# Local attention with the probabilities divided first and the values as stationary operand

## The chip, the cores and the metric

The kernel runs on one core of one Trainium2 chip, as one launch. The metric is the device time of that launch in microseconds, the median of three runs. The core has five engines that run side by side, each with an instruction queue that it works off in order: TensorE (PE, with its weight loads shown apart as PEld), VectorE (DVE), ScalarE (ACT), GpSimd (POOL) and SyncE (SP), which issues most of the transfers. They wait for each other by semaphores.

## The reference, cut to what matters

A sequence of blocks works on an input of 16 sequences of 256 tokens with 128 features: a causal attention, a block of four routed feed-forwards with a small attention, a gated scan, and last a stack of six layers, each a local attention and a gated feed-forward. The change touches the stack alone. In a layer every token attends, in each of 16 heads of 64 features, to the keys of its own window of 32 tokens and of the window before:

```python
qkv = x @ Wqkv
q = l2norm(q) * qs                       # k likewise
q = q * cos * scale + rotate_half(q) * sin * scale
sim = einsum('bhwie,bhwje->bhwij', bq, bk2) * QK_SCALE      # 32 queries, 64 keys
sim = where(mask, -finfo(sim.dtype).max, sim)
attn = softmax(sim, -1)
out = einsum('bhwij,bhwje->bhwie', attn, bv2)
x = x + out.reshape(b, n, INNER) @ Wo    # the input of each half is shifted by a token in half its features
x = x + ffn_layer(x)                     # layer norm, a * gelu(gate), down
```

All of it is in float32.

## The kernel before, in words

`local_attention_layers` (from line 1930) works in tiles of 128 tokens, two for each sequence, so 32 a layer and 192 in all. The stream X stays on the chip, with features on the partitions. One tile passes through these steps, each a small function of one engine:

- POOL copies the shifted input (`shifted_input`) and splits it into a high and a low part (`split_input`); PE makes queries, keys and values by three products each with the split weights (`product`, line 2201); ACT squares them, DVE multiplies with the rotary tables (`rotated`, line 2715) and sums the squares (line 2725); POOL adds the parts (line 2632) and scales to unit length (line 2642); PE turns q and k (`turn`, line 2245), ACT copies them out (QT, KT). ACT copies the values to V, and SP spreads them over windows with transfers (VW, lines 2138 to 2142).
- `scores` (line 2287): 64 products, 8 pairs of heads by 2 heads of the pair (odd) by 4 windows; QT is stationary (64 rows, 32 columns), 64 keys stream. A float32 product is done in two passes, so the trace has 128 weight loads and 128 passes for it.
- DVE: `row_maxima` (line 2743), `centred_scores` (line 2752). ACT: `exponentials` (line 2488), which writes P with the two heads of a pair side by side. DVE: `denominators` (lines 2760 and 2762), the sums over the keys and their reciprocals.
- `probabilities_turned`: PE turns P in eight 128 x 128 pieces, ACT copies them to PT (line 2504).
- `attend` (line 2320): 64 products again; a block of PT (64 rows, 32 columns) is stationary, 64 columns of the values stream. The result has tokens on the partitions: the four windows are four groups of 32 partitions, and the two heads of a pair lie in two banks.
- `normalised_attention` (line 2770): DVE multiplies the result by the reciprocal sums into On. `attention_turned`: PE turns On in eight pieces, ACT copies them to OT (`take_attention_turned`, line 2511), with features on the partitions.
- `project` (line 2348), the sum with X (`add_attention`, line 2778), the layer norm over several steps, and the gated feed-forward (`hidden_up`, `hidden_gate`, `gate`, `gated`, `down`, `add_feed_forward`).

PSUM has four pairs of banks, each shared by several steps; waits keep them apart. Attend and the turned q and P share pair 0; scores, the turned attention, the projection and the mean share pair 1.

The order of the work is written out by hand: each engine has a function `slot(tile)`, which names its steps in order, each with the number of tiles by which it lags (`tile(7)` is the tile seven before the newest). A slot is one tile's worth of work of eight tiles in flight. PE runs `run_flat`: four sequences unrolled, one loop over all sequences of all layers (two slots a turn), and four unrolled at the end. The other engines run `run`: for each layer four sequences unrolled and a loop over the other twelve, within a loop over the layers.

At the first tile of a layer come extra steps, done where `t.first` holds: DVE splits the six parts of the projection weights (`split_weights`, lines 2697 to 2701) and builds the rotary tables; SP waits until the last tile of the layer before is through a step and then asks for that step's weights (`slot` of SP: W_whole, Wo, W1g, vecs_n with W1a, vecs_g, W2, vecs_a). SP takes the spreading of the values in the same queue.

## Time and profile before

| | us |
|---|---|
| median of three runs | 4534.37 (4529.07 to 4538.18) |
| profiled execution, its own time | 4538.7 |
| its span, first to last instruction | 4536.9 |
| TensorE busy | 4005.1 (88%) |
| VectorE busy | 3494.5 (77%) |
| ScalarE busy | 3351.9 (74%) |
| GpSimd busy | 2754.6 (61%) |

The six layers begin near 1300 us and end near 4507 us; the rest is the blocks before and a final norm. The busy time of TensorE counts overlapping passes once, and their ends are modelled, so the distance from one start to the next says more than a duration. A releaser in square brackets is what ended the engine's idle time just before an instruction.

### The profile page before, as it was taken

Reading aid. Unit: us, or ns where it says so; the run is one execution under the profiler, and the core shown is the slowest. Engines: PE = TensorE matmul, PEld = TensorE weight load, DVE = VectorE, ACT = ScalarE, POOL = GpSimd, SP = SyncE. Lnnn points to the kernel's source line nnn. Section 1 sums busy time; section 2 is a strip of 40 time slices with the busy share of each in tenths; the row PEclk is TensorE's granted clock in tenths of the full one; section 3 lists DMA queues with packets and bytes.
Section 4 is the critical chain, followed back from the end, with each engine's and each line's share of the span. In section 5 each row is a group of like instructions: output and inputs, shape, how many; then the busy total and the mean of one; then the engine's idle time right before and its main releaser. Section 6 shows DMA issues by size and latency. Waiting matters only on the chain. (4 is left out here: it accounts for less than half of the span.)

```text
span 4536.9 us, 190857 instructions
## 1 busy us (share of the span) xinstructions
PE 4005.1 (88%) x73408; PEld 3315.6 (73%) x73409; DVE 3494.5 (77%) x6502; ACT 3351.9 (74%) x6191; POOL 2754.6 (61%) x3196
## 2 busy tenths in 40 slices
PE   6888766983678999999999999899998999899997
PEld 3444433761556888888888888788887888788886
DVE  5666466444367899889988899889988899889994
ACT  5767512551337899889988999789987999789995
POOL 3323146353227777677766777677776777677772
PEclk8999887996779999999999999999999999999999
DMA  4000042532202111211112111221112211121111
GB/s 159 1 0 0 0 126 84 200 94 83 85 22 71 46 44 49 59 50 44 49 41 66 48 45 45 59 54 45 44 46 60 53 44 46 47 62 48 45 45 39
DMA packets 141881, 254.98 MB, mean 56 GB/s; under 512 B 34032, under 2 KB 57072, under 8 KB 137072
## 3 DMA queue, kind: packets, MB, share of 16 engines
q1 hardware_dynamic: 133520, 235.31, 18.1%
q0 software_dynamic: 8192, 17.84, 1.3%
q8 instruction: 54, 0.88, 0.1%
q14 instruction: 115, 0.94, 0.1%
HBM read 70.58 MB, written 44.04 MB: 25 GB/s over the span
## 5 line engine op out<-in xcount | busy, mean ns | idle before, releaser
L2632 POOL TENSOR_TENSOR d_rc<-d_rc,d_rs 128x512 f32<-128x512 f32 x768 | 966.8, 1280 | 358.2 <-DVE d_rs L2715 311.6
L2642 POOL TENSOR_TENSOR d_rc<-d_rc,d_inv 128x1024 f32<-128x1024 f32 x384 | 723.2, 1904 | 194.1 <-DVE d_inv L2736 193.7
L2201 PE MATMUL d_pair<-d_W_high,d_xs_high 128*128 128x512 f32 x1152 | 524.7, 455 | 130.8 <-DVE d_W_low L2701 40.0
L2448 ACT ACTIVATE d_sq<-d_pair 128x512 f32<-128x512 f32 x768 | 454.6, 592 | 224.7 <-DVE d_rs L2715 120.7
L2715 DVE TENSOR_TENSOR d_rc<-d_pair,d_rot 128x512 f32<-128x512 f32 x768 | 524.9, 683 | 37.4 <-ACT d_sq L2448 32.0
L2715 DVE TENSOR_TENSOR d_rs<-d_pair,d_rot 128x512 f32<-128x512 f32 x768 | 522.8, 681 | 0.0
L2201 PE MATMUL d_pair<-d_W_high,d_xs_low 128*128 128x512 f32 x1152 | 462.6, 402 | 1.3 <-issue 1.3
L2201 PE MATMUL d_pair<-d_W_low,d_xs_high 128*128 128x512 f32 x1152 | 463.1, 402 | 0.0
L2725 DVE TENSOR_REDUCE d_ss<-d_sq 128x16 f32<-128x1024 f32 x384 | 448.3, 1209 | 0.0
L2743 DVE TENSOR_REDUCE d_mx<-d_pair 128x16 f32<-128x1024 f32 x192 | 234.9, 1223 | 256.5 <-PE d_pair L2287 256.4
L2348 PEld LDWEIGHTS d_pair<-d_OT,d_Wo 128*128 128x128 f32 x3072 | 381.6, 196 | 18.4 <-issue 1.5
L2201 PEld LDWEIGHTS d_pair<-d_W_high,d_xs_high 128*128 128x128 f32 x1152 | 221.8, 193 | 227.2 <-issue 183.3
L2348 PE MATMUL d_pair<-d_OT,d_Wo 128*128 128x128 f32 x3072 | 383.0, 279 | 0.9 <-issue 0.8
L2245 PE MATMUL d_pair<-d_ident,d_rc 128*128 128x128 f32 x3072 | 368.0, 273 | 1.0 <-ACT d_sq L2448 1.0
L2245 PEld LDWEIGHTS d_pair<-d_ident,d_rc 128*128 128x128 f32 x3072 | 342.5, 141 | 2.1 <-issue 1.7
L2320 PE MATMUL d_pair<-d_VW,d_PT 64*32 64x64 f32 x18432 | 283.0, 225 | 14.1 <-issue 14.1
L2287 PE MATMUL d_pair<-d_KT,d_QT 64*32 64x64 f32 x24576 | 285.9, 226 | 4.9 <-issue 4.9
L2287 PEld LDWEIGHTS d_pair<-d_KT,d_QT 64*32 64x32 f32 x24576 | 254.3, 105 | 48.9 <-issue 48.9
L2320 PE MATMUL d_pair<-d_V,d_PT 64*32 64x64 f32 x6144 | 284.4, 226 | 4.9 <-issue 4.9
L2320 PEld LDWEIGHTS d_pair<-d_VW,d_PT 64*32 64x32 f32 x18432 | 255.8, 105 | 23.8 <-issue 15.9
L2497 ACT ACTIVATE d_V<-d_pair 128x512 f32<-128x512 f32 x384 | 224.3, 584 | 55.2 <-DMA d_VW<-d_V 21.9
L2201 PEld LDWEIGHTS d_pair<-d_W_high,d_xs_low 128*128 128x128 f32 x1152 | 221.4, 192 | 53.2
(382 smaller groups left out, 10387.1 us busy)
## 6 DMA issues: line engine op xcount, KB each, us to landing
d_VW<-d_V SPq DMA_DIRECT2D x768, 128.0 KB, 2.4
d_VW<-d_V SPq DMA_DIRECT2D x576, 64.0 KB, 2.0
leaf_rows<-a_zeros SPq DMA_DIRECT2D x12, 1152.0 KB, 14.6
q_xrow<-leaf_rows SPq DMA_DIRECT2D x24, 576.0 KB
leaf_out<-q_yrow SPq DMA_DIRECT2D x24, 512.0 KB
d_W_whole<-Wqkv_dram SPq DMA_DIRECT2D x7, 1536.0 KB, 6.5
f_xrow<-leaf_rows SPq DMA_DIRECT2D x8, 576.0 KB, 3.7
b_table<-q_w_dram SPq DMA_DIRECT2D x4, 1024.0 KB, 8.2
```

The costliest lines, as they stand in the source:

```text
L2201: mm = nc.tensor.matmul(target, x_part[:, t.par, :], w_part[:, c, :], start=n == 0, stop=n == 2)
L2245: mm = nc.tensor.transpose(ps[:, hp // 4, (hp % 4) * 128:(hp % 4) * 128 + 128], source(hp), ident[:])
L2287: mm = nc.tensor.matmul(s_pair[WIN * w:WIN * w + WIN, odd, hp * DH:hp * DH + DH], QT[rows, hp, WIN * w:WIN * w + WIN], KT[rows, hp, at + W ...
L2320: mm = nc.tensor.matmul(o_pair[WIN * w:WIN * w + WIN, odd, hp * DH:hp * DH + DH], PT[rows, hp, WIN * w:WIN * w + WIN], window_values(t, w, ...
L2348: mm = nc.tensor.matmul(proj_bank[:, 0:128], Wo[:, hp, :], OT[:, hp, :], start=hp == 0, stop=hp == HP - 1)
L2448: nc.scalar.activation(sq[:, half, 512 * j:512 * j + 512], ps[:, j, :], ACT.Square).then_inc(s[f"s{qk}{j}_ready"], 1)
L2497: nc.scalar.activation(V[:, t.par, j, :], v_pair[:, j, :], ACT.Copy).then_inc(s[f"v{j}_ready"], 1)
L2632: nc.gpsimd.tensor_tensor(own[:, :, a, :], own[:, :, a, :], other[:, :, 1 - a, :], ALU.add).then_inc(s[f"add{qk}_ready"], 1)
L2642: nc.gpsimd.tensor_tensor(heads(rc[:, t.par, half, :]), heads(rc[:, t.par, half, :]), inv[:, t.par, half, :].unsqueeze(2).to_broadcast([12 ...
L2715: ins = nc.vector.tensor_tensor(heads(target), heads(ps[:, j, :]), rot[:, t.par, half, cs, :].unsqueeze(1).to_broadcast([128, HP, DH]), AL ...
L2725: nc.vector.tensor_reduce(ss[:, half, :], heads(sq[:, half, :]), AX_X, ALU.add).then_inc(s[f"ss{qk}_ready"], 1)
L2743: nc.vector.tensor_reduce(mx[:], s_pair[:].rearrange("p a (h n) -> p (a h) n", n=DH), AX_X, ALU.max)\
```

## The change

The probabilities are divided by their sums on VectorE, in place, before they are turned (`normalised`; the semaphore is pn_ready). In `attend` the values are the stationary operand and PT streams; the result then has features on the partitions, one head of a pair in the lower half of the partitions and the other in the upper half, and is already turned. ScalarE copies it to OT at once. `normalised_attention`, `attention_turned`, the tile On and the semaphores on_ready and ot_done go. With a stage less, the later steps lag one tile less on every engine. ScalarE and GpSimd run `run_flat`, VectorE a new `run_by_layer`; waits that stood at first tiles only stand in every slot there. In the new order of the layer change SP asks for vecs_n ahead of W1g, W1a and the feed-forward's weights are asked for together one slot after, and VectorE splits the part v0 of the weights after the layer norm. To make the first layer's waits on x_ready constant, that semaphore starts at 32.

```diff
+X_READY_AHEAD = SEQS * 2
...
-            eng.wait_ge(s[name], tile * per + (per if part is None else part))
+            eng.wait_ge(s[name], tile * per + (per if part is None else part) + (X_READY_AHEAD if name == "x_ready" else 0))
...
+        def run_by_layer(eng, slot):
...
+            for b in range(UNROLLED):
+                peeled(0, b)
+            with eng.Fori(UNROLLED, SEQS) as seq:
+                for par in range(2):
+                    slot(lambda behind: FlatTile(seq, par, behind, first=False))
+            with eng.Fori(1, LAYERS) as l:
+                for par in range(2):
+                    slot(lambda behind: FlatTile(l * SEQS, par, behind, first=par == behind))
+                with eng.Fori(1, SEQS) as b:
+                    for par in range(2):
+                        slot(lambda behind: FlatTile(l * SEQS + b, par, behind, first=False))
             for b in range(UNROLLED):
                 peeled(LAYERS, b)
...
                 t = tile(4)
                 if t.live and t.first:
+                    wait(sp, "xn_ready", t, -1)
+                    sp.sem_inc(s["gate_sp"], 1)
+                    sp.dma_start(vecs_n[:], of_layer("vecs_n", t.l).rearrange("o p n -> p (o n)")).then_inc(s["vecs_n_in"], 16)
                     wait(sp, "upg_done", t, -1)
...
                 t = tile(5)
                 if t.live and t.first:
-                    wait(sp, "xn_ready", t, -1)
-                    sp.sem_inc(s["gate_sp"], 1)
                     wait(sp, "upa_done", t, -1)
                     sp.sem_inc(s["gate_sp"], 1)
-                    sp.dma_start(vecs_n[:], of_layer("vecs_n", t.l).rearrange("o p n -> p (o n)")).then_inc(s["vecs_n_in"], 16)
...
-                t = tile(6)
-                if t.live and t.first:
                     wait(sp, "g_ready", t, -1, HCH)
...
             def probabilities_turned(t):
                 if not t.live:
                     return
-                wait(pe, "p_ready", t)
+                wait(pe, "pn_ready", t)
...
+                turned = flat_pair(o_pair)
                 for hp in range(HP):
-                    for odd in range(2):
-                        rows = slice(64 * odd, 64 * odd + 64)
-                        for w in range(4):
-                            mm = nc.tensor.matmul(
-                                o_pair[WIN * w:WIN * w + WIN, odd, hp * DH:hp * DH + DH],
-                                PT[rows, hp, WIN * w:WIN * w + WIN],
-                                window_values(t, w, odd)[:, hp * DH:hp * DH + DH], start=True, stop=True)
+                    for w in range(4):
+                        for odd in range(2):
+                            rows = slice(64 * odd, 64 * odd + 64)
+                            at = 128 * hp + WIN * w
+                            mm = nc.tensor.matmul(turned[rows, at:at + WIN], window_values(t, w, odd)[:, hp * DH:hp * DH + DH],
+                                                  PT[rows, hp, WIN * w:WIN * w + WIN], start=True, stop=True)
                 mm.then_inc(s["pv_done"], 1)
-
-            def attention_turned(t):
...
-                turn(ot_pair, lambda hp: On[:, hp, :, :].rearrange("p a d -> p (a d)"), "ot_done")
...
             def slot(tile):                 # TensorE
                 queries(tile(0), 1)
                 keys(tile(0), 0)
-                down(tile(7))
-                centred(tile(5))
+                down(tile(6))
+                centred(tile(4))
...
-                project(tile(4))
-                normalised_turned(tile(5))
+                project(tile(3))
+                normalised_turned(tile(4))
                 queries_turned(tile(1))
                 keys_turned(tile(1))
-                hidden_up(tile(6))
-                attention_turned(tile(3))
+                hidden_up(tile(5))
                 probabilities_turned(tile(2))
                 values(tile(0), 0)
-                hidden_gate(tile(5))
+                hidden_gate(tile(4))
                 scores(tile(1))
                 attend(tile(2))
...
             def take_attention_turned(t):
...
-                wait(act, "ot_done", t)
+                wait(act, "pv_done", t)
                 wait(act, "proj_done", t, -1)
-                nc.scalar.activation(OT[:].rearrange("p h t -> p (h t)"), flat_pair(ot_pair), ACT.Copy).then_inc(s["ot_ready"], 1)
+                nc.scalar.activation(OT[:].rearrange("p h t -> p (h t)"), flat_pair(o_pair), ACT.Copy).then_inc(s["ot_ready"], 1)
...
                 exponentials(tile(3))
-                squares_centred(tile(6))
+                take_attention_turned(tile(4))
+                squares_centred(tile(5))
...
                 take_keys_turned(tile(2))
-                take_attention_turned(tile(4))
                 take_probabilities_turned(tile(3))
                 lengths(tile(1))
 
-            run(act, slot)
+            run_flat(act, slot)
...
-            def normalised_attention(t):
...
-                nc.vector.tensor_tensor(On[:].rearrange("p h a d -> p a h d"), o_pair[:].rearrange("p a (h d) -> p a h d", d=DH),
-                                        rden[:].rearrange("p (h a) -> p a h", a=2).unsqueeze(3).to_broadcast([128, 2, HP, DH]),
-                                        ALU.mult).then_inc(s["on_ready"], 1)
+            def normalised(t):
...
+                probabilities = P[:].rearrange("p h a d -> p (h a) d")
+                nc.vector.tensor_tensor(probabilities, probabilities, rden[:].unsqueeze(2).to_broadcast([128, HEADS, DH]), ALU.mult)\
+                    .then_inc(s["pn_ready"], 1)
...
                 split_weights(tile(1), ("v1",))
-                denominators(tile(3))
                 row_maxima(tile(2))
                 inverse_lengths(tile(1))
                 centred_scores(tile(2))
-                normalised_attention(tile(3))
-                split_weights(tile(0), ("q1", "k0", "q0", "k1", "v0"))
+                split_weights(tile(0), ("q1", "k0", "q0", "k1"))
                 tables(tile(0))
                 rotated(tile(0), 0, "q", 1)
-                add_feed_forward(tile(7))
+                denominators(tile(2))
+                normalised(tile(2))
+                add_feed_forward(tile(6))
                 rotated(tile(0), 0, "q", 0)
-                layernorm(tile(5))
+                layernorm(tile(4))
+                split_weights(tile(0), ("v0",))
                 rotated(tile(0), 1, "k", 0)
 
-            run(dve, slot)
+            run_by_layer(dve, slot)
```

## Rows read from the trace of the kernel before

**Rows 1.** The page, part 2: TensorE's busy tenths in 40 slices.
```profile
PE   6888766983678999999999999899998999899997
```

**Rows 2.** Ten tiles: busy of PE, PEld, DVE, ACT, POOL; granted clock; DMA.
```profile
1640.00:1795.00 155.00, 152.78 (x3450) 136.88 (x3449) 140.43 (x240) 141.22 (x261) 118.21 (x141) 1.00 0.18 47
```

**Rows 3.** Waits, 1620 to 1840 us: who for whom, total us, times, longest.
```profile
DVE d_mx L2743 <- PE d_pair L2287: 17.4, 14, 1.3
...
PE d_pair L2201 <- issue: 2.9, 7, 0.5
```

**Rows 4.** Timeline of TensorE in one tile: start, us, what, count, idle before.
```profile
3003.85 0.22 PE L2320 MATMUL d_pair<-d_V,d_PT 64*32 64x64 f32 x1
3004.50 0.49 PE L2201 MATMUL d_pair<-d_W_high,d_xs_high 128*128 128x512 f32 x1 [0.43 <-issue]
...
3008.99 1.95 PE L2348 MATMUL d_pair<-d_OT,d_Wo 128*128 128x128 f32 x16
...
3013.29 1.04 PE L2245 MATMUL d_pair<-d_ident,d_On 128*128 128x128 f32 x8
3014.17 1.04 PE L2245 MATMUL d_pair<-d_ident,d_P 128*128 128x128 f32 x8
```

**Rows 5.** Timeline of VectorE: row maxima of some tiles, one tile's centred scores.
```profile
2890.82 1.16 DVE L2743 TENSOR_REDUCE d_mx<-d_pair 128x16 f32<-128x1024 f32 x1
...
2918.82 1.23 DVE L2743 TENSOR_REDUCE d_mx<-d_pair 128x16 f32<-128x1024 f32 x1
...
2980.93 1.23 DVE L2743 TENSOR_REDUCE d_mx<-d_pair 128x16 f32<-128x1024 f32 x1 [1.44 <-PE d_pair L2287]
...
3002.72 1.22 DVE L2743 TENSOR_REDUCE d_mx<-d_pair 128x16 f32<-128x1024 f32 x1 [4.12 <-PE d_pair L2287]
...
3004.34 1.16 DVE L2752 TENSOR_TENSOR d_sc<-d_pair,d_mx 128x1024 f32<-128x1024 f32 x1
...
3018.34 1.23 DVE L2743 TENSOR_REDUCE d_mx<-d_pair 128x16 f32<-128x1024 f32 x1 [1.44 <-PE d_pair L2287]
...
3033.81 1.23 DVE L2743 TENSOR_REDUCE d_mx<-d_pair 128x16 f32<-128x1024 f32 x1 [1.20 <-PE d_pair L2287]
```

**Rows 6.** Timeline of one attend: first and last pass, then early weight loads.
```profile
3018.22 0.21 PE L2320 MATMUL d_pair<-d_VW,d_PT 64*32 64x64 f32 x1
...
3019.48 0.22 PE L2320 MATMUL d_pair<-d_V,d_PT 64*32 64x64 f32 x1
...
3018.22 0.10 PEld L2320 LDWEIGHTS d_pair<-d_V,d_PT 64*32 64x32 f32 x1
...
3018.25 0.11 PEld L2320 LDWEIGHTS d_pair<-d_V,d_PT 64*32 64x32 f32 x1
...
3018.30 0.12 PEld L2320 LDWEIGHTS d_pair<-d_V,d_PT 64*32 64x32 f32 x2
```

**Rows 7.** Timeline of weight loads in the final norm, where one column streams.
```profile
4525.75 0.19 PEld L1547 LDWEIGHTS o_var<-o_mean_w,o_xsq 128*128 128x128 f32 x1 [0.24 <-issue]
...
4527.86 0.97 PEld L1547 LDWEIGHTS o_var<-o_mean_w,o_xsq 128*128 128x128 f32 x8
```

**Rows 8.** VectorE's operations by line: count, busy us, mean ns, idle before.
```profile
L2770 DVE TENSOR_TENSOR d_On<-d_pair,d_rden 128x1024 f32<-128x1024 f32 x10 | 12.1, 1210 | 0.0
L2760 DVE TENSOR_REDUCE d_den<-d_P 128x16 f32<-128x1024 f32 x10 | 12.1, 1206 | 0.0
...
L2701 DVE TENSOR_TENSOR d_W_low<-d_W_whole,d_W_cut 128x512 fp32r<-128x512 f32 x30 | 20.5, 684 | 0.0
```

**Rows 9.** Timeline of ScalarE: the exponentials of the same tile.
```profile
3005.99 1.14 ACT L2488 ACTIVATE d_P<-d_sc 128x512 f32<-128x512 f32 x2
```

**Rows 10.** Waits, 1600 to 4500 us.
```profile
ACT d_V L2497 <- DMA d_VW<-d_V: 20.6, 5, 4.1
ACT d_xn L2540 <- DMA d_vecs_n<-vecs_n_dram: 18.3, 5, 4.8
...
ACT L2545 <- issue: 7.4, 4, 1.9
```

More of the change, by code:

```diff
@@ L2035, in local_attention_layers, with __init__ @@
         class FlatTile:
-            def __init__(self, seq, par, behind):
+            def __init__(self, seq, par, behind, first=True):
                 self.k = seq * 2 + par - behind
@@ L2086, in run_flat, with peeled @@
                     slot(lambda behind: FlatTile(seq, par, behind))
+            for b in range(UNROLLED):
+                peeled(LAYERS, b)
+        def run_by_layer(eng, slot):
+            def peeled(l, b):
+                for par in range(2):
+                    slot(lambda behind: Tile(l, b, par, behind))
+            for b in range(UNROLLED):
+                peeled(0, b)
[6 more added lines that the diff above has]
+                with eng.Fori(1, SEQS) as b:
+                    for par in range(2):
+                        slot(lambda behind: FlatTile(l * SEQS + b, par, behind, first=False))
             for b in range(UNROLLED):
@@ L2207, in queries @@
                 if j == 1:
-                    wait(pe, "g_ready", t, -6, HCH)
+                    wait(pe, "g_ready", t, -5, HCH)
                     if t.edge:
@@ L2220, in keys @@
                 if j == 0:
-                    wait(pe, "h_ready", t, -7, HCH)
+                    wait(pe, "h_ready", t, -6, HCH)
                     if t.edge:
@@ L2237, in values @@
                     if t.edge:
-                        wait(pe, "g_ready", t, -5, HCH)
+                        wait(pe, "g_ready", t, -4, HCH)
                         wait(pe, "kt_ready", t, -1)
@@ L2251, in queries_turned @@
                 wait(pe, "finq_ready", t)
-                wait(pe, "on_ready", t, -2)
+                wait(pe, "ot_ready", t, -2)
                 if t.edge:
@@ L2273, in scores @@
                 wait(pe, "qt_ready", t)
-                wait(pe, "ot_ready", t, -2)
+                wait(pe, "xm_ready", t, -2)
+                wait(pe, "xn_ready", t, -3)
                 if t.edge:
@@ L2344, in project @@
                 if t.edge:
-                    wait(pe, "sc_ready", t, 2)
+                    wait(pe, "sc_ready", t, 1)
                     wait(pe, "xm_ready", t, -1)
@@ L2380, in hidden_up @@
                 wait(pe, "xn_ready", t)
-                wait(pe, "sk0_ready", t, 6)
+                wait(pe, "sk0_ready", t, 5)
                 if t.edge:
@@ L2391, in hidden_gate @@
                 wait(pe, "xn_ready", t)
-                wait(pe, "kt_ready", t, 4)
+                wait(pe, "kt_ready", t, 3)
                 if t.edge:
@@ L2555, in slot @@
             def slot(tile):
-                gate(tile(7))
+                gate(tile(6))
                 load_exp(tile(3))
@@ L2599, in shifted_input @@
                     return
-                if not (isinstance(t.l, int) and t.l == 0):
-                    wait(pool, "x_ready", t, -32)
+                wait(pool, "x_ready", t, -SEQS * 2)
                 wait(pool, "xs_split", t, -1)
@@ L2660, in slot @@
                 split_input(tile(2))
-                shifted_middle(tile(7))
+                shifted_middle(tile(6))
                 unit_length(tile(3), 0, "q")
@@ L2665, in slot @@
                 shifted_input(tile(1))
-            run(pool, slot)
+            run_flat(pool, slot)
         @block.vector
         def _(dve):
+            dve.sem_inc(s["x_ready"], X_READY_AHEAD)
             dve.wait_ge(s["consts_in"], 80)
@@ L2810, in slot @@
             def slot(tile):
-                add_attention(tile(5))
+                add_attention(tile(4))
                 rotated(tile(1), 1, "k", 1)
```

47 lines of the change are left out of this document (17 added, 30 removed).

## The prediction

> **What bounds the kernel now.** I read the page's busy shares first, then the busy time of a stretch by engine, then the waits of the same stretch, and last one tile's timeline on TensorE, because each of them narrows the one before. The page shows the six layers of local attention as the long tail in which TensorE is at nine tenths [rows 1]. A stretch of 155 us in the middle of a layer holds ten tiles: TensorE is busy 152.78 us of it, VectorE 140.43, ScalarE 141.22, GpSimd 118.21, at a granted clock of 1.00 [rows 2]. The reader is to see there that one engine has no slack, and that the next two have 1.4 us a tile. The waits say the same from the other side: VectorE waits for TensorE's scores 17.4 us in 14 tiles, 1.24 us a tile, and TensorE waits for nothing but its own loop head, 2.9 us in 7 turns of two tiles, 0.2 us a tile [rows 3]. The timeline has TensorE's instructions one behind the other from 3004.50 to the end of the tile [rows 4]. The start of the row maxima gives the pace: 3002.72, 3018.34, 3033.81, so 15.62 and 15.47 us in turn, 15.54 on average [rows 5]. So a regular tile costs what TensorE issues, in order; anything on other engines is free up to 1.2 us a tile.
>
> **The change, part by part.**
>
> *The second transposes go.* TensorE no longer turns On: eight passes, from 3013.29 to the next group's 3014.17, 0.88 us a tile on the engine that sets the pace [rows 4]. That is a gain in full.
>
> *The attend step changes shape.* It stays 64 products in two passes each, 128 weight loads and 128 passes. Today a load brings 32 columns of PT and 64 columns of values stream; tomorrow a load brings 64 columns of values and 32 columns of PT stream. Today it is spread over eight parts of the array (two halves of the rows, four groups of output partitions); tomorrow the output half equals the row half, so only two parts are ever used, in turn. Today's 128 passes start between 3018.22 and 3019.48, 1.26 us, 10 ns apart [rows 6].
> How long is a load? Where one column streams, the loads set the pace: eight loads of 128 float32 columns last 0.97 us and one of them 0.19 us, so they are (0.97 - 0.19)/7 = 0.111 us apart [rows 7], 0.87 ns a column. The turning of P, with loads and streams of 128 columns, is paced alike: (1.04 - 0.27)/7 = 0.110 us, where 0.27 is one pass [rows 4]. So a 32-column load takes 28 ns, a 64-column load 55.5 ns, a stream of 32 columns 27 ns.
> Today such loads hide by running side by side: the two loads of one part (the V rows) start at 3018.22 and 3018.25, 0.03 us apart as 28 ns asks for, while from the first of these rows to the last, 3018.22 to 3018.30, sixteen loads start in all [rows 6]. That is one every 5 to 6 ns, so about five at a time, which takes several parts. Tomorrow there are two parts. If each part takes its loads one behind the other, each does 64 loads, and the step lasts 63 x 55.5 = 3.50 us from first to last start, against 1.26: 2.24 us more a tile. Bounds of this cost: at today's 10 ns a pass it costs nothing; if the streams set the pace (27 ns on two parts, 13.5 ns a pass) it lasts 1.71 us and costs 0.45; if no two loads run side by side, 127 x 55.5 = 7.05 us and 5.8 more. I take 2.24: today's rows show loads in different parts side by side and loads of one part 28 ns apart, and nothing shows two loads of one part at once.
>
> A rule of the Trainium skill bears on this. The projection's sixteen loads into all rows go at 0.112 us, (1.95 - 0.27)/15 [rows 4], which is one load of 128 columns; its streams of 128 columns run beneath. The Trainium skill, page TensorE: Matmul & The Clock Gate, section "Part 3: Packing small matmuls", says that a weight load overlaps a running matmul only when the two are in different row groups. By that rule load and stream would add up there to twice the pace seen, so this trace does not bear it out; what it would make of the time is a rival below.
>
> *The loop head.* The 0.41 us at every second tile [rows 3] follows a step that runs as fast as it is issued. A step that waits for its loads lets the issue run ahead, so I count these 0.2 us a tile as gone (bounds 0 and 0.2).
>
> *Division ahead of the turning.* VectorE loses the product on On, 1.210 us, and gains one of equal size on P in place. Bounds: 1.16 us (the centred scores, equally large) and twice the 0.684 us that half the size takes between SBUF tiles, 1.37 us [rows 8]. I take 1.21: no change, and VectorE's wait of 1.24 us covers the rest. But the sum, its reciprocal and the product now stand ahead of the turning of P. From the row maxima at 3002.72 to that turning at 3014.17 are 11.45 us, less 0.88. The chain needs 2.8 (to the end of the centred scores), 1.4 (q rotated, two products of half the size), 1.5 and 1.2, some 6.9 us [rows 5, 8], so it is early by 3.7.
>
> *Attention taken by ScalarE.* The copy to OT keeps its size and moves up behind the exponentials. Those end at 3007.13 and the projection starts at 3008.99 [rows 4, 9]; the copy takes about 1.03 us as now, which leaves 0.8 us. A longer attend widens that. Cost nothing.
>
> *One stage less, flat loops.* Each wait of the later stages shifts by one tile with its producer. ScalarE and GpSimd get the loop TensorE has; its loop head cost TensorE 0.41 us in two tiles, and ScalarE and GpSimd have more than that to spare.
>
> *The layer change.* Three things are late now, five times each. (a) VectorE splits the new weights between the row maxima of 2890.82 and 2918.82, 28.0 us of nearly unbroken work [rows 5]. Order and amount are almost kept, so that tile stays at 28 us, and also hides the longer attend. (b) The tile from 2980.93 to 3002.72 lasts 21.79 us, 6.3 too long [rows 5]: ScalarE waits for d_VW (20.6 us in all) and for vecs_n (18.3 us in all) [rows 10], both because SP stands at a wait for the tile before. In the new order vecs_n is asked for first and SP's waits look at a tile that is through one slot earlier, so I take 6.3 x 5 = 31 us as gain (bounds 0 and 39, the two sums). (c) ScalarE starts its loop anew at the end of a layer, 7.4 us of issue in all [rows 10]. With one loop over all layers I count 6 of it as gone (bounds 0 and 7.4).
>
> **The sum.** A regular tile: -0.88 + 2.24 - 0.2 = +1.16 us. It applies to 178 of the 192 tiles: not to the five of (a), nor to the first nine, whose attend already takes long. 178 x 1.16 = 206. Less 37 at the layer changes: +169. The profiled execution took 4538.7 us (span 4536.9): 4708. It is 4.3 us above the median of the runs shown: **4704 us**. Its own range: 53 ns a load (-25) and everything of the layer change won (-10) below, nothing won there (+37) and the loop head kept (+36) above: 4650 to 4780.
> The Trainium skill, page TensorE: Matmul & The Clock Gate, section "LDWEIGHTS (loading the stationary operand)", gives columns divided by 1.2 in ns, whatever the depth: 53.3 ns for 64 columns, an estimate that would make the sum 4680. Rows 7 agree with the form, at 111 ns against 107 for 128 columns.
>
> **Rivals.** *Faster: the loads don't decide.* The 64-column load is taken in two halves side by side, as 32-column groups are today, or issue goes on setting the pace. For it: sixteen loads in 0.08 us [rows 6]; against it: the array's parts shown working side by side are four times as many as the change uses. At 10 ns a pass a tile falls by 0.88, to 14.66, still above VectorE's 14.0: 178 x 0.88 = 157, with 37 from the layer change 4340. At 13.5 ns, -0.88 + 0.45 - 0.1 = -0.53: 4403. It decides below 17 ns a pass, where 0.88 us and the loop head are used up. I give it 4375.
> *Slower still: a load doesn't overlap the stream of its own part.* Then a part needs 55.5 + 27 ns a pass, 63 x 82.5 = 5.20 us, +3.94 - 0.88 - 0.2 = 2.86 a tile: 5006. The projection's pace speaks against it [rows 4]. It is what the section of the Trainium skill named above (TensorE: Matmul & The Clock Gate, Part 3) would do here.
> *Even: the attend is fast, but the copy to OT comes late.* The 0.8 us of cover is gone as soon as the exponentials slip by that; at 0.9 us late on every tile TensorE's gain is eaten, 4530 less the layer change, 4500. Against it: ScalarE has 1.4 us a tile to spare [rows 2].
>
> **How the numbers follow.** Chances: forecast 0.66, faster rival 0.24, slower still 0.05, even 0.05. Each of the others alone is below the forecast by half or more, so the time is 4704. The forecast's own range holds about 0.58; to leave out no more than 0.2 the range goes down into the faster rival, to 4370, and up to 4780. Both signs are in it because one unknown, the pace of a 64-column load, decides. 0.2% is about what a measurement of this kernel can tell from no change. Faster: 0.24 and most of the even case, 0.27; same 0.03; slower 0.70.
>
> **What would show it.** Right: attend's 128 passes start over some 3.5 us, with loads of about 55 ns a part, regular tiles at 16.7 us, VectorE's wait for the scores above 2 us, no wait for vecs_n, the split tile still near 28 us. Wrong: passes 10 to 14 ns apart, tiles of 14.7 to 15.0 us; or a TensorE that waits for the divided P or for OT; or layer changes as long as now.

## The result, and the profile after

The changed kernel takes **5155.13 us** (median of 8 runs, 5146.7 to 5163.17), the kernel before beside it 4531.86 us (8 runs, 4525.11 to 4538.18). The ratio is 1.1376, 95% interval 1.1364 to 1.1388: 13.8% slower, 623 us, where 4704 and +173 were forecast. The sign was right, and the time lies far outside the range of 4370 to 4780.

The first view of the changed kernel is the busy time of a stretch by engine, with [rows 2]'s columns (stretch, us, then PE, PEld, DVE, ACT, POOL, granted clock, share and speed of the DMA).

```profile
2033.00:2550.00 517.00, 471.73 (x9178) 415.32 (x9165) 381.79 (x649) 387.23 (x707) 320.71 (x381) 1.00 0.15 39
```

Before, TensorE was busy in 152.78 of 155 us. Now it is busy in 91% of the stretch, at the same clock of 1.00, and the others are idler too. So the time didn't go into work alone: something is waited for. The waits of the changed kernel from 1620 to 1840 us say who waits (as [rows 3]: who for whom, us in all, times, longest).

```profile
DVE d_rc L2721 <- ACT d_sq L2454: 32.4, 12, 2.8
ACT d_V L2503 <- PE d_pair L2342: 27.9, 12, 2.4
DVE d_mx L2749 <- PE d_pair L2307: 25.1, 12, 2.1
...
PE d_pair L2357 <- DVE X L2811: 14.5, 11, 1.3
```

The last row is new: TensorE, which waited for nothing but its loop head, waits 1.3 us a tile for VectorE's X ahead of the projection. VectorE's wait for the scores rose from 1.24 to 2.1 us, as forecast. TensorE's timeline of one tile, from its first product to that of the next (columns as in [rows 4]):

```profile
1701.78 0.50 PE L2220 MATMUL d_pair<-d_W_high,d_xs_high 128*128 128x512 f32 x1
...
1707.74 2.05 PE L2357 MATMUL d_pair<-d_OT,d_Wo 128*128 128x128 f32 x16 [1.32 <-DVE X L2811]
...
1712.66 1.07 PE L2264 MATMUL d_pair<-d_ident,d_P 128*128 128x128 f32 x8 [0.34 <-ACT d_QT L2470]
...
1716.93 0.30 PE L2342 MATMUL d_pair<-d_PT,d_VW 64*64 64x32 f32 x4
...
1720.63 0.22 PE L2342 MATMUL d_pair<-d_PT,d_V 64*64 64x32 f32 x1
1720.88 0.49 PE L2220 MATMUL d_pair<-d_W_high,d_xs_high 128*128 128x512 f32 x1
```

The tile lasts 1720.88 - 1701.78 = 19.10 us, against 15.54 before [rows 5]. Three things are to be seen against [rows 4]. Attend goes from 1716.93 to 1720.63, 3.70 us, where it took 1.26 [rows 6]. The projection starts 5.96 us into the tile, where it started 3008.99 - 3004.50 = 4.49 us into it. And the turning of P starts 10.88 us into it, where it started 9.67 us into it. By the projection's 1.47 and the 0.88 of the transposes that went, it should be 0.59 later; of the other 0.62 the row puts 0.34 down to a wait for ScalarE's copy of the turned queries, QT. How attend's loads run, in the timeline of TensorE's weight loads:

```profile
1717.04 0.14 PEld L2342 LDWEIGHTS d_pair<-d_PT,d_V 64*64 64x64 f32 x1
1717.04 0.14 PEld L2342 LDWEIGHTS d_pair<-d_PT,d_VW 64*64 64x64 f32 x1
1717.09 0.14 PEld L2342 LDWEIGHTS d_pair<-d_PT,d_V 64*64 64x64 f32 x1
```

Two loads start together, one for each part, and the next pair follows 0.05 us later; over the step, 3.70/63 = 58.7 ns a load. VectorE in the same tile:

```profile
1703.47 0.69 DVE L2721 TENSOR_TENSOR d_rc<-d_pair,d_rot 128x512 f32<-128x512 f32 x1 [2.66 <-ACT d_sq L2454]
...
1704.67 1.21 DVE L2766 TENSOR_REDUCE d_den<-d_P 128x16 f32<-128x1024 f32 x1
1705.92 0.25 DVE L2768 RECIPROCAL d_rden<-d_den 128x16 f32<-128x16 f32 x1
1706.20 1.23 DVE L2776 TENSOR_TENSOR d_P<-d_P,d_rden 128x1024 f32<-128x1024 f32 x1
1707.35 0.34 DVE L2811 SCALAR_TENSOR_TENSOR X<-d_pair,d_vecs_a,XM 128x128 f32 x1
...
1708.80 0.15 DVE L2789 RECIPROCAL d_rstd<-d_std 128x1 f32<-128x1 f32 x1
1708.99 0.35 DVE L2792 TENSOR_SCALAR d_xh<-d_pair,d_rstd 128x128 f32<-128x128 f32 x1
1709.25 0.68 DVE L2721 TENSOR_TENSOR d_rc<-d_pair,d_rot 128x512 f32<-128x512 f32 x1
```

and ScalarE:

```profile
1704.30 1.02 ACT L2517 ACTIVATE d_OT<-d_pair 128x1024 f32<-128x1024 f32 x1
...
1707.00 0.28 ACT L2536 ACTIVATE d_std<-d_xsq_sum,d_eps 128x1 f32<-128x1 f32 x1
...
1710.65 0.60 ACT L2454 ACTIVATE d_sq<-d_pair 128x512 f32<-128x512 f32 x1 [1.05 <-DVE d_rs L2721]
...
1711.48 1.03 ACT L2470 ACTIVATE d_QT<-d_pair 128x1024 f32<-128x1024 f32 x1
```

The sum, reciprocal and division of P take 1704.67 to 1707.35, 2.7 us, between q's first rotation and X. X, the normalised residual xh, k's rotation, ScalarE's square of k, xn and the copy QT all stand behind them. The division itself lasts 1.23 us, where 1.21 was forecast.

The layer change did better than forecast. VectorE's row maxima around one:

```profile
2568.60 1.23 DVE L2749 TENSOR_REDUCE d_mx<-d_pair 128x16 f32<-128x1024 f32 x1 [2.09 <-PE d_pair L2307]
2598.73 1.22 DVE L2749 TENSOR_REDUCE d_mx<-d_pair 128x16 f32<-128x1024 f32 x1 [0.68 <-PE d_pair L2307]
2617.74 1.23 DVE L2749 TENSOR_REDUCE d_mx<-d_pair 128x16 f32<-128x1024 f32 x1 [2.09 <-PE d_pair L2307]
```

One long tile of 30.13 us is left, then 19.01 again. Over the five changes the excess over the regular pace is 10.9 to 12.4 us each, 11.5 on average, where the kernel before had 19.0 to 24.6, 22.0 on average. The two profiled executions lie 613 us apart (5152.1 and 4538.7). 179 periods of 3.57 us more = 639, less 5 x 10.5 = 52, is +586 from the tenth tile to the 189th (3476.8 against 2890.5 us by the starts of attend). The first nine periods give 26 (184.9 against 158.9), and 1 is left for what lies around.

### The profile page after: what moved, and what is told of

It is laid out like the page before. It is cut to its first block and busy times, and to the rows that moved or that the text cites. A ratio compares the mean times of both kernels' runs of the same rounds, so it can differ in the third digit from the quotient of the medians.

```text
span 5150.1 us, 189259 instructions
## 1 busy us (share of the span) xinstructions
PE 4405.7 (86%) x71872; PEld 3627.3 (70%) x71873; DVE 3515.2 (68%) x6502; ACT 3376.9 (66%) x6190; POOL 2755.7 (54%) x3196
## 5 line engine op out<-in xcount | busy, mean ns | idle before, releaser
L2342 PE MATMUL d_pair<-d_PT,d_VW 64*64 64x32 f32 x18432 | 757.5, 220 | 3.0 <-issue 3.0
L2342 PEld LDWEIGHTS d_pair<-d_PT,d_VW 64*64 64x64 f32 x18432 | 735.4, 135 | 21.7 <-issue 4.2
L2342 PE MATMUL d_pair<-d_PT,d_V 64*64 64x32 f32 x6144 | 730.1, 220 | 3.2 <-issue 3.2
L2357 PE MATMUL d_pair<-d_OT,d_Wo 128*128 128x128 f32 x3072 | 400.3, 284 | 248.0 <-DVE X L2811 243.9
L2342 PEld LDWEIGHTS d_pair<-d_PT,d_V 64*64 64x64 f32 x6144 | 596.9, 136 | 2.9 <-issue 2.9
L2357 PEld LDWEIGHTS d_pair<-d_OT,d_Wo 128*128 128x128 f32 x3072 | 364.5, 195 | 330.2 <-DVE X L2811 324.2
```

The lines of the kernel that those rows point to most:

```text
L2342: mm = nc.tensor.matmul(turned[rows, at:at + WIN], window_values(t, w, odd)[:, hp * DH:hp * DH + DH], PT[rows, hp, WIN * w:WIN * w + WIN], ...
L2357: mm = nc.tensor.matmul(proj_bank[:, 0:128], Wo[:, hp, :], OT[:, hp, :], start=hp == 0, stop=hp == HP - 1)
```

## The experiments

The theory after this reading had two costs: the attend loads on two parts, and VectorE's 2.7 us ahead of X. The rival was that the long attend makes the waits for X too. A table first; "tile" is the mean of 16 regular tiles of the profiled run.

| run | what differs | us | ratio to before, 95% | tile, us |
|---|---|---|---|---|
| before | | 4531 to 4537 | | 15.54 |
| after | the change | 5155 | 1.1364 to 1.1388 | 19.11 |
| e1 | after, old products | 4752 | 1.0465 to 1.0500 | 16.88 |
| e2 | after, X ahead of the sum | 5154 | 1.1344 to 1.1384 | 19.08 |
| e3 | e1 and e2 | 4754 | 1.0469 to 1.0504 | 16.90 |
| e4 | before, new products | 4908 | 1.0802 to 1.0838 | 17.63 |
| e7 | after, sum and division last | 4959 | 1.0918 to 1.0951 | 18.06 |
| e8 | e7, old products | 4786 | 1.0542 to 1.0575 | 17.19 |
| e9 | e7, attend on four parts | 4788 | 1.0550 to 1.0587 | 17.19 |
| e11 | after, vecs_n as before | 5184 | 1.1419 to 1.1450 | 19.10 |
| e12 | four parts, GpSimd divides | 4633 | 1.0205 to 1.0245 | 16.21 |
| e13 | two parts, GpSimd divides | 4940 | 1.0881 to 1.0918 | 17.92 |
| e14 | after, division of one head | 4874 | 1.0727 to 1.0762 | 17.60 |
| e15 | e14, old products | 4509 | 0.9924 to 0.9957 | 15.62 |
| e16 | before, layer change only | 4486 | 0.9884 to 0.9912 | 15.52 |
| e17 | e14, QT early | 4870 | 1.0728 to 1.0762 | 17.61 |
| e18 | after, QT early | 5170 | 1.1382 to 1.1418 | 19.20 |
| e19 | e15, QT early | 4505 | 0.9930 to 0.9970 | 15.64 |
| e20 | e21, small copy to OT | 4731 | 1.0415 to 1.0453 | 16.85 |
| e21 | one head, at the end | 4866 | 1.0720 to 1.0756 | 17.59 |

**The attend step alone, and everything but it (e4, e1).** e4 is the kernel before with only this edit:

```diff
-                            mm = nc.tensor.matmul(o_pair[WIN * w:WIN * w + WIN, odd, hp * DH:hp * DH + DH],
-                                PT[rows, hp, WIN * w:WIN * w + WIN], window_values(t, w, odd)[:, hp * DH:hp * DH + DH], ...)
+                            mm = nc.tensor.matmul(turned[rows, at:at + WIN],
+                                window_values(t, w, odd)[:, hp * DH:hp * DH + DH], PT[rows, hp, WIN * w:WIN * w + WIN], ...)
```

> The kernel before with only the attend step's products changed (64-column loads of values, 32 columns of P streaming, two parts of the array); everything else as before, the second transposes and the division of On included. The attention so lies turned where it is read unturned, so its values are wrong; work and waits are the same. Two-cost theory: 15.53 + 2.35 - 0.2 = 17.7 us a tile, and no wait for X at the projection: 4532 + 178 x 2.15 = about 4910. Rival 'the long attend causes the waits for X too': 19 us a tile or more, above 5100.

Measured: 4908 us. The row maxima of e4:

```profile
2054.72 1.23 DVE L2743 TENSOR_REDUCE d_mx<-d_pair 128x16 f32<-128x1024 f32 x1 [1.45 <-PE d_pair L2287]
2072.32 1.23 DVE L2743 TENSOR_REDUCE d_mx<-d_pair 128x16 f32<-128x1024 f32 x1 [1.20 <-PE d_pair L2287]
```

17.60 us from one to the next, 17.63 on average, +2.09, and TensorE waits for no X. The rival falls: attend costs its own 2.1 us and nothing behind it. e1 takes the same edit back in the changed kernel:

> The changed kernel with the attend step's products as they were before (a 32-column load of turned probabilities, 64 columns of values streaming, eight parts of the array); the division ahead of the turning and the order on every engine stay as changed. The attention comes out unturned and is taken so: its values are wrong, its work and its waits are the same. Two-cost theory (the loads on two parts cost 2.3 us a tile; the sum, reciprocal and division of P ahead of VectorE's X cost 1.5 us at the projection's wait for X, and 0.6 to 0.9 at the turnings behind it): the wait for X stays, a regular tile falls from 19.10 to 16.9 us, the time to about 4760. Rival 'the long attend causes all the waits': the waits for X go with it, the tile falls to 14.65 us (15.53 less the eight passes that went), the time to about 4360.

Measured: 4752 us, a tile of 16.88: with attend as before, the wait for X stays. So a second cost of some 2.2 us exists (16.88 against 15.54 - 0.88).

**X first (e2, e3).** The order on VectorE:

```diff
+                add_feed_forward(tile(6))
                 denominators(tile(2))
                 normalised(tile(2))
-                add_feed_forward(tile(6))
```

> The changed kernel with one edit in VectorE's order: the addition that makes X stands ahead of the sum, reciprocal and division of P instead of behind them. Two-cost theory: TensorE's wait for X at the projection goes (1.5 us a tile), and most of the 0.6 to 0.9 us at the turnings behind it; attend stays at 3.7 us; a regular tile is 16.7 to 17.2 us, the time 4730 to 4820. Rival 'the long attend causes all the waits': no change, 19.1 us and 5155. Rival 'the turning of P is late in any order': the wait moves to the divided P, tile about 18.5 us, time above 5000.

Measured: 5154, no change, which the theory had missed. It is the number of the rival that e4 and e1 had ruled out, so the theory lacked something else. The waits of e2 from 1620 to 1840 us have this row instead of that for X:

```profile
PE d_pair L2375 <- DVE d_xh L2792: 13.6, 11, 1.3
```

The turning of xh, TensorE's next step, waits as long. Several of TensorE's steps depend on VectorE in a row; moving one ahead only hands the wait on. e3 has both edits:

> Both edits at once: the attend products as before the change, and X ahead of the division. (Attention unturned, so its values are wrong; work and waits are the same.) Two-cost theory: nothing is left but the eight passes that went and the layer changes: a regular tile 14.65 to 15.0 us, the time 4340 to 4420. Rival 'a third cost, the copy to OT or the divided P, is late by itself': tile at 15.5 us or more, time 4500 or more.

Measured: 4754, as e1. The theory "behind X" is replaced by "ahead of everything that half of the tile waits for".

**The sum and division last (e7, e8, e9).**

```diff
-                denominators(tile(2))
-                normalised(tile(2))
                 add_feed_forward(tile(6))
 ...
                 rotated(tile(0), 1, "k", 0)
+                denominators(tile(2))
+                normalised(tile(2))
```

> The changed kernel with the sum, reciprocal and division of P at the very end of VectorE's order of a tile, behind X, q's second rotation, the layer norm and k's rotation; nothing else. Theory 'VectorE's 2.7 us stand between q's first rotation and everything TensorE waits for in that half of the tile' (the run with X alone moved ahead only changed the wait for X into one for the normalised residual): both waits go, attend stays at 3.7 us, a regular tile falls from 19.10 to 16.6 to 17.0 us, the time to 4710 to 4790. Rival 'VectorE and ScalarE simply have no room for the new order': the wait moves again, to the turning of P or to the hidden layer, tile 18.5 us or more, above 5040.

Measured: 4959, between the two: 1.05 us a tile came back, and TensorE now waits 1.0 us at the turning of P, for the division. With the old products:

> The same order on VectorE, and the attend products as before the change (attention unturned, so its values are wrong; work and waits are the same). Theory: both costs are gone, and the eight passes that went count in full: a regular tile of 14.65 to 14.9 us, the time 4340 to 4400. Rival 'VectorE, with 14.1 us of work a tile, becomes the bound or its order late elsewhere': tile 15.2 us or more, above 4450.

Measured: 4786, slower than e1 by 34 us, so the theory was wrong here. The waits of e8, 1640 to 1800 us:

```profile
DVE d_rc L2721 <- ACT d_sq L2454: 13.9, 9, 1.6
ACT d_length L2463 <- DVE d_ss L2731: 13.7, 9, 1.5
DVE d_rstd L2789 <- ACT d_std L2536: 11.0, 10, 1.1
...
PE d_pair L2264 <- DVE d_P L2776: 8.7, 9, 1.0
```

The second and third rows close a ring, a chain of waits that comes back to its start once a tile. ScalarE's and VectorE's timelines of e8, merged in order of time:

```profile
1701.14 0.23 ACT L2463 ACTIVATE d_length<-d_ss 128x32 f32<-128x32 f32 x1 [1.52 <-DVE d_ss L2731]
...
1709.88 0.28 ACT L2536 ACTIVATE d_std<-d_xsq_sum,d_eps 128x1 f32<-128x1 f32 x1
1710.20 0.16 DVE L2789 RECIPROCAL d_rstd<-d_std 128x1 f32<-128x1 f32 x1 [1.10 <-ACT d_std L2536]
...
1715.93 2.33 DVE L2731 TENSOR_REDUCE d_ss<-d_sq 128x16 f32<-128x1024 f32 x2
...
1718.34 0.23 ACT L2463 ACTIVATE d_length<-d_ss 128x32 f32<-128x32 f32 x1 [1.52 <-DVE d_ss L2731]
```

From the length to the deviation ScalarE waits for nothing, from the deviation to the sums of squares VectorE waits for nothing, and the next length, which waits for those sums, starts 17.20 us after the first: that is the tile. VectorE's wait for the square of q, the first row of the waits, is not in the ring, as VectorE waits once more behind it, for the deviation. In e8 the 2.7 us stand in VectorE's half of the ring, and the copy to OT, now ahead of the deviation, stands in ScalarE's half. Before, the sum and the division of On stood between the sums of squares and q's rotation, outside it. e9 is e7 with attend on four parts; TensorE's output half is swapped for the upper four pairs:

```diff
+                                rows, to = slice(64 * odd, 64 * odd + 64), slice(64 * (odd ^ bank), 64 * (odd ^ bank) + 64)
+                                mm = nc.tensor.matmul(turned[to, at:at + WIN], ...)
```

> The same order on VectorE, and the attend products on four parts of the array instead of two: for the upper four pairs of heads the output half is the other one than the row half, pairs h and h + 4 take turns, and the rows of Wo lie accordingly. All is computed as in the reference. Theory (loads of one part one behind the other, 58.6 ns each, parts side by side): 32 loads a part, 1.85 us from first to last start instead of 3.70; a regular tile 14.8 to 15.2 us, the time 4380 to 4450, below the kernel before. Rival 'loads that share their rows don't go side by side': attend stays at 3.7 us and the time at that of the run with two parts.

First and last passes of one attend of e9:

```profile
1680.50 0.32 PE L2344 MATMUL d_pair<-d_PT,d_VW 64*64 64x32 f32 x8
...
1682.35 0.22 PE L2344 MATMUL d_pair<-d_PT,d_V 64*64 64x32 f32 x1
```

1.85 us, half of 3.70: the price is loads per part, as the forecast had it. The time of 4788 missed its expectation; the tile is that of e8 (17.19 us in both), so the ring of e8 accounts for it.

**The division on GpSimd (e13, e12).** The sum stands ahead of the layer norm, and GpSimd multiplies behind its addition for q.

> The changed kernel with the division of P on GpSimd, behind its addition for q, and the sum and reciprocal on VectorE between q's second rotation and the layer norm, where the runs before showed 1.1 us of waiting for the deviation; attend on two parts as changed; all is computed. Theory (ring): VectorE's ring loses the 1.2 us of the division and 1.1 of the sum's 1.46 go into its wait: a regular tile 16.7 to 17.2 us, time 4730 to 4800. Rival 'GpSimd, slower at it, makes the turning of P late': a wait for P at the turning, tile 17.8 us or more, above 4900.

> The same, with the attend products on four parts of the array (1.85 us from first to last start). All is computed. Theory (ring): a regular tile 14.9 to 15.4 us, time 4390 to 4480, below the kernel before. Rival 'GpSimd makes the turning of P late': tile 16 us or more, above 4590.

Measured: 4940 and 4633. Both are better than e7 and e9 by some 20 and 155 us, both miss their expectation, and neither beats the kernel before. In both, TensorE no longer waits for P but 0.36 us for QT.

**One head only (e14, e15).** Sum, reciprocal and division of one head of sixteen, at the changed place:

```diff
-                nc.vector.tensor_reduce(den[:], P[:].rearrange("p h a d -> p (h a) d"), AX_X, ALU.add)
+                nc.vector.tensor_reduce(den[:, 0:1], P[:].rearrange("p h a d -> p (h a) d")[:, 0:1, :], AX_X, ALU.add)
```

> The changed kernel, its order untouched, with the sum, the reciprocal and the division of P done for one head of the sixteen (the other heads stay undivided, so the values are wrong): three instructions of 2.7 us become three of some 0.4 us in all, at the same place and with the same waits. Theory 'VectorE's 2.7 us sit in a ring that nothing else covers: q's first rotation, X and layer norm, sums of squares, ScalarE's length, tables and square of q, and q's rotation of the next tile': a regular tile falls from 19.10 to 16.8 to 17.1 us, time 4750 to 4800, the pace of the attend step alone. Rival 'the copy of the attention on ScalarE, now ahead of the layer norm, is the cause': tile stays above 18 us, time above 4950.

> The same one-head division, and the attend products as before the change (values wrong; attention unturned, fifteen heads undivided). Theory: both costs gone, a regular tile 14.65 to 15.0 us, time 4350 to 4410. Rival 'the copy on ScalarE': 15.4 us or more, above 4490.

Measured: 4874 and 4509, tiles of 17.60 and 15.62, between theory and rival. The three instructions account for 19.11 - 17.60 = 1.5 us. The 0.85 us over 16.75 that are left in e14 have another cause. (In e15, 0.97 over 14.65, the small division itself is held up as well; the last section shows it.)

**The copy of the queries (e17, e18, e19).** TensorE's last wait in e14 was for QT, so that copy was moved ahead of the square of k on ScalarE, and the turning of P ahead of the hidden layer on TensorE.

> The one-head kernel (sum, reciprocal and division for one head of sixteen, so the values are wrong) with ScalarE's copy of the turned queries ahead of the square of k's first half, and TensorE's turning of P ahead of the hidden layer. Theory 'the turning of P waits for that copy because the second transposes no longer stand between': tile from 17.62 to 16.8 to 17.0 us, time 4730 to 4775. Rival 'something else sets the pace': tile stays at 17.4 us or more, above 4835.

> The changed kernel with the same two moves and nothing else; all is computed. Theory: the wait for the copy goes, the wait for X stays: tile from 19.10 to 18.2 to 18.5 us, time 4995 to 5050. Rival 'the wait for the copy is only the shadow of the wait for X, and X comes later by as much': within 15 us of 5155.

> The one-head kernel with the attend products as before the change (values wrong; attention unturned) and the same two moves. Theory: nothing is left of the three costs: tile from 15.62 to 14.7 to 15.1 us, time 4350 to 4420. Rival 'ScalarE or VectorE sets the pace by now': 15.4 us or more, above 4470.

Measured: 4870, 5170 and 4505, nothing gained in any. The theory fell: in e17 TensorE still waits 0.3 us a tile for that copy. The reading that was left is that the square of k, xn and the copies of queries and keys start late as a group.

**The copy to OT (e21, e20).** What makes them late was the last question: k's rotation follows the layer norm, the layer norm waits for the deviation, and the deviation now stands behind the copy to OT. e21 is e14 with its three small instructions last; e20 also copies an eighth:

```diff
-                nc.scalar.activation(OT[:].rearrange("p h t -> p (h t)"), flat_pair(o_pair), ACT.Copy)
+                nc.scalar.activation(OT[:, 0, :], flat_pair(o_pair)[:, 0:128], ACT.Copy)
```

> The one-head kernel (sum, reciprocal and division for one head of sixteen, so the values are wrong) with these three at the end of VectorE's order of a tile. Theory 'the copy of the attention, moved ahead of the layer norm's squares on ScalarE, holds the deviation and with it the layer norm, k's rotation and the copies behind': the deviation comes no earlier, VectorE waits some 1 us for it, the tile stays at 17.4 to 17.7 us, time 4840 to 4880. Rival 'the three instructions, small as they are, were the rest': tile 16.7 to 17.0 us, time 4710 to 4770.

> The same, with ScalarE copying 128 columns of the attention instead of 1024 (the rest of OT stays zero, so the values are wrong): the copy takes some 0.25 us instead of 1.0. Theory: the deviation is 0.75 us earlier, k's rotation and the copies behind it too, and nothing is left but the attend step: tile 16.7 to 17.0 us, time 4710 to 4780. Rival 'ScalarE's copies of the turned queries and keys set the pace whatever stands ahead': tile stays at 17.4 us or more, above 4835.

Measured: 4866 and 4731, both as the theory had them. In e21 VectorE stands ready and waits for the deviation:

```profile
1716.91 0.16 DVE L2789 RECIPROCAL d_rstd<-d_std 128x1 f32<-128x1 f32 x1 [0.96 <-ACT d_std L2536]
```

In e20 that wait is 0.21 us, and the row maxima follow each other at 16.8:

```profile
2057.41 1.23 DVE L2750 TENSOR_REDUCE d_mx<-d_pair 128x16 f32<-128x1024 f32 x1 [1.45 <-PE d_pair L2307]
2074.17 1.23 DVE L2750 TENSOR_REDUCE d_mx<-d_pair 128x16 f32<-128x1024 f32 x1 [0.70 <-PE d_pair L2307]
```

**The layer change (e11, e16).** e11 puts the request for vecs_n back behind W1g and the wait for the hidden layer:

> The changed kernel with SP asking for vecs_n where it did before: behind the wait for the previous tile's hidden layer and behind W1g. Theory 'vecs_n asked for late is what the tile of 21.79 us cost': ScalarE waits for vecs_n again, 3.7 to 6.3 us at each of five layer changes, 5173 to 5186 us. Rival 'the new loops and the shorter pipeline won the layer change, not vecs_n': within 8 us of 5155.

Measured: 5184. ScalarE waits for vecs_n again, 15.0 us at five changes, and the whole costs some 26 us more (3502.4 against 3476.8 by the starts of attend). e16 makes the layer-change part of the change alone, in the kernel before (SP's order, the flat loops, `run_by_layer`, v0 later).

> The kernel before with only the layer-change part of the change: SP asks for vecs_n first and waits for tiles one slot earlier, ScalarE and GpSimd run one loop over all layers, VectorE its loop by layers, v0 is split behind the layer norm. Attention as before; all is computed. Theory (the layer change is won apart from the rest): a change costs 11 us over the regular pace instead of 19 to 24, five times some 10 us: 4470 to 4495 us, faster than both kernels. Rival 'those gains hang on the slower attend, which hides things': 4520 us or more.

Measured: **4486 us**, ratio 0.9898 (0.9884 to 0.9912), faster than the kernel before, 4533 beside it, by 1.0%. The row maxima around one change of e16:

```profile
2860.43 1.23 DVE L2763 TENSOR_REDUCE d_mx<-d_pair 128x16 f32<-128x1024 f32 x1 [1.36 <-PE d_pair L2307]
2888.36 1.16 DVE L2763 TENSOR_REDUCE d_mx<-d_pair 128x16 f32<-128x1024 f32 x1
2903.89 1.23 DVE L2763 TENSOR_REDUCE d_mx<-d_pair 128x16 f32<-128x1024 f32 x1 [1.04 <-PE d_pair L2307]
```

27.93 us, as the 28.0 of [rows 5], and then the regular pace; the tile of 21.79 is gone.

## Why the prediction was right and wrong

By the tiles of four kernels the 3.57 us come out in order: 15.54 -> 17.63 (e4, new products) -> 16.85 (e20, second transposes gone, next to no division and copy) -> 17.59 (e21, the copy to OT in full) -> 19.11 (after, the division in full). That is +2.09 - 0.78 + 0.74 + 1.52. The order of the steps is one of several; in another the last two share their cost differently.

- *The attend step changes shape:* right. +2.24 with 0.2 of the loop head given back was +2.04, measured 2.09. A load took 58.7 ns instead of 55.5, on two parts side by side, and e9 shows the rule by halving it. The rival "slower still" (82.5 ns a pass) is wrong, though its time was nearer. The Trainium skill, page TensorE: Matmul & The Clock Gate, section "Part 3: Packing small matmuls", whose rule that rival was, is not borne out by these 58.7 ns. The estimate of 53.3 ns for such a load, worked out from its section "LDWEIGHTS (loading the stationary operand)", is 9% below them.
- *The second transposes go:* 0.88 forecast, 0.78 by the difference of e4 and e20, in which TensorE waits for no other engine. In the changed kernel the gain is eaten by the next two.
- *Division ahead of the turning:* **the step that failed.** "I take 1.21: no change, and VectorE's wait of 1.24 us covers the rest", and P "is early by 3.7". The duration was right (1.23), and so was the reader of P. What was left out is every other reader behind these three instructions in VectorE's order. The trace of before shows how thin those covers were, in VectorE's timeline of the tile of [rows 4]:

```profile
3006.54 0.68 DVE L2715 TENSOR_TENSOR d_rc<-d_pair,d_rot 128x512 f32<-128x512 f32 x1
...
3007.74 0.34 DVE L2807 SCALAR_TENSOR_TENSOR X<-d_pair,d_vecs_a,XM 128x128 f32<-128x128 f32 x1
...
3009.19 0.16 DVE L2784 RECIPROCAL d_rstd<-d_std 128x1 f32<-128x1 f32 x1
```

X was through at 3008.1 and the projection started at 3008.99: 0.9 us of cover, against 2.7 us put ahead of it. The product on On that went had stood just ahead of q's rotation, but that gave back only 0.35 us there, as the rotation now waits 2.66 us for the square of q. So X starts 1707.35 - 1701.78 = 5.57 us into the tile, where it started 3007.74 - 3004.50 = 3.24 us into it: 2.33 later, and the projection 1.47 later. (The projection doesn't read X. It writes the bank in which the addition reads the product `down`, `proj_bank` and `down_bank` of the kernel.) The 1.24 us of waiting for the scores lie elsewhere in the tile and cover nothing here. Price: 1.5 us a tile beside the late copy of the next point, 270 us in all.

- *Attention taken by ScalarE:* "Cost nothing" was wrong too, by the 0.74 us between e20 and e21. The cover of 0.8 us was worked out for the projection, which reads OT. Behind the copy on ScalarE stands the layer norm's deviation, and that had no cover:

```profile
3008.88 0.28 ACT L2530 ACTIVATE d_std<-d_xsq_sum,d_eps 128x1 f32<-128x1 f32 x1
...
3011.05 0.60 ACT L2448 ACTIVATE d_sq<-d_pair 128x512 f32<-128x512 f32 x1 [0.44 <-DVE d_rs L2715]
```

The deviation ended at 3009.16, and VectorE took it at 3009.19. Either moved step makes k's rotation late, and ScalarE already waited 0.44 us for that. The two prices overlap: in the changed kernel the deviation ends at 1707.28 and VectorE, late by the division, takes it at 1708.80 without a wait. The copy's 0.74 shows once the three instructions are small; what it costs beside the full division was not measured, and 2.26 is the price of the two together. The rival "even" had the copy late, but for the wrong reader, and only with a fast attend.

- *The layer change:* right in kind. -37 was forecast, e16 measures -48 alone. The tile of 21.79 went, as forecast for (b): the five of its kind lay 36 us over the pace in all, 31 was taken. The split tile stayed at 27.93 in e16, as (a) had it. In the changed kernel it is 30.13 or more; e4, with the new attend alone, has 28.0 there and e1, without it, 30.1, so it hides the longer attend as forecast, but not the moved steps. The rest of the gain is the two tiles ahead of a split, 0.9 to 1.8 us too long each in four of the five changes before and regular after; which of the moves gave that was not tested.
- *Not to the first nine:* a miss of 26 us.
- *The sums:* the low end of the forecast's own range does not follow from its terms, as 4704 - 25 - 10 is 4669 and not 4650. The 17 ns a pass of the faster rival use up the 0.88 us alone; with the loop head it is 18.4. Neither bears on the 4704.

The list of what would show it wrong named a TensorE that waits for the divided P or for OT; it waited for X, which the list did not have. What stays open is how far a better order of the steps could take the new attend: e12 came closest, 2.2% above before, and there ScalarE, VectorE and GpSimd are all late in turn.

## What to carry to other kernels

A step that is moved in an engine's order delays everything behind it up to its old place, and its price is read at each of those readers, at its own cover, not at the reader of its result. A wait found elsewhere in the period covers nothing, and a wait that ends when one step is moved ahead can come back at the next one, at the same size. Change one thing at a time: the part of this change that touched the layer boundary was worth 1%, hidden under parts that cost 15%.

## What the runs showed of the hardware

A VectorE product of two tiles in SBUF can be held up by one of GpSimd. The division of one head, 128x64, in e14, and then in e15 (line, engine, operation, tiles, count | busy us, mean ns | idle before):

```profile
L2776 DVE TENSOR_TENSOR d_P<-d_P,d_rden 128x64 f32<-128x64 f32 x9 | 2.0, 225 | 0.3
```

```profile
L2776 DVE TENSOR_TENSOR d_P<-d_P,d_rden 128x64 f32<-128x64 f32 x11 | 11.7, 1060 | 0.4
```

The same instruction takes 225 ns in the one and 1060 ns in the other. In e15 it starts while GpSimd's products by inv run, and ends with them; GpSimd's and VectorE's timelines of e15:

```profile
1702.14 3.77 POOL L2647 TENSOR_TENSOR d_rc<-d_rc,d_inv 128x1024 f32<-128x1024 f32 x2
```

```profile
1704.87 1.12 DVE L2776 TENSOR_TENSOR d_P<-d_P,d_rden 128x64 f32<-128x64 f32 x1
1705.91 0.34 DVE L2811 SCALAR_TENSOR_TENSOR X<-d_pair,d_vecs_a,XM 128x128 f32 x1
```

1702.14 + 3.77 = 1705.91, where VectorE's next instruction starts. In e14 GpSimd is through before VectorE gets there. So VectorE loses about 0.8 us a tile there, ahead of X; how much of e15's 0.97 us that makes was not measured. The Trainium skill, page SBUF — State Buffer, section "SBUF: two separate sides", says that the two engines share one pair of ports, that a VectorE operation with two SBUF inputs needs it against a GpSimd operation that reads SBUF, and that whoever comes second waits for the whole instruction; this trace agrees, with 1060 against 225 ns. The division of On had one input in PSUM, the division of P has both in SBUF. In the changed kernel itself GpSimd is through in time, and the division takes 1.23 us.
